# Differential attention kernel: three small steps of the pair loop stand behind later score pieces

### What is the reference?

```python
def attn(X):                      # X: 8 rows x 512 tokens x 128, 16 heads, each with two maps
    A1 = Q1 @ K1.T * scaling      # causal, softmax over keys
    A2 = Q2 @ K2.T * scaling
    O = (softmax(A1) - lam * softmax(A2)) @ V
    rms = sqrt(mean(O * O, -1) + EPS)
    return (O / rms * rms_scale * (1 - LAMBDA_INIT)) @ W_o.T
x = x + layernorm(attn(layernorm(x)))
x = x + layernorm(feed_forward(layernorm(x)))   # with iterative top-128 routing
```

### What was edited?

The output transposes move from behind score piece 1 to behind piece 2 on TensorE. On VectorE the normalisation moves from behind the maxima of piece 1 to behind those of piece 3, and the sum of squares from behind those of piece 7 to behind those of piece 6. No instruction is added or taken away.

```diff
@@ TensorE, body
-                            if j == 1 and pair_at(b, p, -2):
+                            if j == 2 and pair_at(b, p, -2):
                                 out_transpose(pair_at(b, p, -2))
                             if j in (3, 6) and prev:
                                 values(prev, j // 3 - 1)
@@ VectorE, body
                             g = j // 2
+                            if j == 6 and pair_at(b, p, -3):
+                                square_sum(pair_at(b, p, -3))
                             if j % 2 == 0:
                                 continue
-                            if g == 0 and pair_at(b, p, -2):
+                            if g == 1 and pair_at(b, p, -2):
                                 normalise(pair_at(b, p, -2))
...
-                            if g == 3 and pair_at(b, p, -3):
-                                square_sum(pair_at(b, p, -3))
```

### What did one profiled run look like?

One profiled execution on the slowest core, in us unless ns is written; L12 is line 12 of the kernel. 1 busy time (PEld: TensorE's weight loads), 2 busy tenths in 40 slices (PEclk: granted clock), 3 DMA queues, 4 the chain that ended last, 5 costly groups with the idle time before them and its releaser, 6 DMA issues. The chain is left out here.

```text
span 815.6 us, 23439 instructions
## 1 busy us (share of the span) xinstructions
PE 691.4 (85%) x7520; PEld 413.4 (51%) x7520; DVE 666.1 (82%) x1775; ACT 523.9 (64%) x1031; POOL 364.7 (45%) x949
## 2 busy tenths in 40 slices
PE   0877689999999999999999999999998692599980
PEld 0444345555555555555555555555553291177660
DVE  5666678898888888898988898889895459888947
ACT  0545316777777777787777777777776453678642
POOL 4444414555555555565656565656564730000000
PEclk9998757999999999999999999999997996899995
DMA  4699974222222222212221212122100000000003
GB/s 135 221 376 385 336 266 128 66 60 61 59 62 57 63 62 58 64 57 63 57 69 51 69 52 71 49 62 57 52 4 2 1 2 1 0 1 1 1 1 103
DMA packets 67498, 67.03 MB, mean 82 GB/s; under 512 B 10002, under 2 KB 58068, under 8 KB 67412
## 3 DMA queue, kind: packets, MB, share of 16 engines
q1 hardware_dynamic: 67412, 65.84, 25.5%
HBM read 33.17 MB, written 31.72 MB: 80 GB/s over the span
## 5 line engine op out<-in xcount | busy, mean ns | idle before, releaser
L935 DVE TENSOR_REDUCE nmax<-psum 128x1 f32<-128x512 f32 (+3 forms) x768 | 408.2, 593 | 52.6 <-PE psum L772 52.0
L905 ACT ACTIVATE probs<-psum 128x512 f32<-128x512 f32 x640 | 346.8, 597 | 136.9 <-PE psum L800 136.7
L704 POOL TENSOR_SCALAR_AFFINE_SELECT probs<-probs 128x256 f32<-128x256 f32 (+1 forms) x448 | 191.2, 447 | 192.5 <-ACT probs L905 192.4
L768 PE MATMUL psum<-k_st,q_st 48*128 48x512 bf16 (+3 forms) x1024 | 262.9, 310 | 7.2 <-DVE res L394 2.7
L800 PE MATMUL psum<-q_st,k_st 51*128 51x512 bf16 (+3 forms) x1024 | 214.2, 306 | 5.8 <-ACT probs L905 4.8
L770 PE MATMUL psum<-diag_r,diag_l 64*128 64x128 bf16 x1024 | 206.1, 223 | 0.0
L772 PE MATMUL psum<-diag_r,diag_l 64*128 64x64 bf16 x1024 | 184.4, 192 | 0.0
L817 PE MATMUL psum<-probs,v_aug 128*17 128x512 f32 (+3 forms) x2048 | 167.9, 447 | 2.3 <-POOL probs L704 2.3
L772 PEld LDWEIGHTS psum<-diag_r,diag_l 64*128 64x128 bf16 x1024 | 100.4, 98 | 42.1 <-issue 5.5
L800 PEld LDWEIGHTS psum<-q_st,k_st 51*128 51x128 bf16 x1024 | 68.8, 95 | 70.2 <-ACT probs L905 36.3
L770 PEld LDWEIGHTS psum<-diag_r,diag_l 64*128 64x128 bf16 x1024 | 98.5, 97 | 7.3 <-issue 0.3
(11 more groups left out here) (172 smaller groups left out, 822.6 us busy)
## 6 DMA issues: line engine op xcount, KB each, us to landing
q_st<-q_scratch SPq DMA_DIRECT2D x128, 96.0 KB, 2.4
k_st<-k_scratch SPq DMA_DIRECT2D x128, 96.0 KB, 2.5
q_scratch<-probs SPq DMA_DIRECT2D x16, 384.0 KB, 3.4
k_scratch<-probs SPq DMA_DIRECT2D x16, 384.0 KB, 3.1
v_scratch<-v_out SPq DMA_DIRECT2D x8, 544.0 KB, 3.7
v_aug<-v_scratch SPq DMA_DIRECT2D x64, 68.0 KB, 1.8
q_scratch<-probs SPq DMA_DIRECT2D x16, 256.0 KB, 3.1
k_scratch<-probs SPq DMA_DIRECT2D x16, 256.0 KB, 3.0
```

The lines of the kernel that those rows point to most:

```text
L704: ins = nc.gpsimd.affine_select(out=v, in_=v, compare_op=ALU.is_ge, fill=0.0, base=0, pattern=[[0, v.shape[1]], [1, P]], channel_multiplie ...
L768: nc.tensor.matmul(bank[:, a * w:(a + 1) * w], q_st[r0:r0 + KR, s, qb * P:w], k_st[r0:r0 + KR, s, 0:w], start=True, stop=False)
L905: nc.scalar.activation(probs[:, p % 2, g, j % 2], psum[:, exp_bank(p, j), :], ACT.Exp, scale=SCALE).then_inc(s_prob, 1)
L935: nc.vector.tensor_reduce(nmax[:, p % 2, qb, combos[0]:combos[-1] + 1:2], bank[:, 0:len(combos) * w].rearrange("p (a n) -> p a n", n=w), A ...
```

### What were the times without the change?

| what | value |
|---|---|
| time, median of 3 runs (lowest to highest) | 817.17 us (816.03 to 817.37) |
| the profiled execution: its time, its span | 817.36 us, 815.6 us |
| busy, share of span: PE, DVE, ACT, POOL | 85%, 82%, 64%, 45% |
| busy in 350 to 450 us: PE, DVE, ACT, POOL | 95.53, 89.45, 75.07, 58.40 us |
| granted TensorE clock in 350 to 450 us | 1.00 |
| one pair in the steady loop (output transposes at 389.71 and 397.77 us) | 8.06 us |

### Did it help?

The changed kernel takes 786.85 us (median of 4 runs, 785.1 to 789.34) against 816.7 us before (4 runs, 816.03 to 817.37).

A forecast was written before the change was run, and what follows sets the result against it. The prediction took TensorE as tightest, busy 95.53 of 100 us: 0.36 us a pair over 62 pairs is about 22 us, of which 20 us was counted after possible new waits, giving 797 us, range 789 to 811 us.

The forecast's parts named there:

- The wait for ScalarE's copy, 0.36 us a pair, goes because a piece and its tile fill it.: Before TensorE's output transposes: piece 2 and its tile, about half a microsecond of work, fill the 0.36 us gap.
- It is worth about 22 us.: Over the kernel: filling the transposes' wait saves 0.36 us a pair, 62 pairs, about 22 us.
- if nothing else takes over: Condition on the gain of about 22 us; VectorE was named next, its only gap 0.71 us of an 8.06 us pair.
- TensorE's only regular gap is that one.: TensorE in the steady loop: busy 95.53 of 100 us, its only regular gap before the output transposes, 20.4 us in all.
- The normalisation only has to let TensorE run ahead.: VectorE's order: the 0.84 us normalisation moves to where TensorE does the first values part and makes no tiles.
- The sum of squares fills VectorE's gap of 0.71 us.: On VectorE: the 0.28 us sum of squares moves into its 0.71 us gap during TensorE's second part of the values.
- Some of the gain, 2 us, is lost to new waits at the ring or at the exponentials.: Piece 3 then follows piece 0's exponential closely; possible waits there or at the ring leave 20 us of about 22 us.
- The strongest way to the other side, a late normalisation that holds up the maxima of piece 4 and TensorE at the ring.: Ring stall exceeds the wait removed, some 0.1 us a pair net, giving 823 us; chance of slower 0.09.

### Why was the prediction right in sign and too small?

The main cause of the 29.85 us is that the normalisation was taken out of a loop through TensorE, VectorE and ScalarE that set the pace of the pairs; only then did the later place of the output transposes save anything. With the normalisation alone moved the kernel took 802.93 us, with the transposes alone 818.57 us (nothing), with both 786.73 us, and the sum of squares added nothing to that (786.85 us).

The score tiles of a pair for the row maxima are numbered 0 to 11. Tile 7 is the last one ahead of the second values part, and it takes the ring bank of tile 4, so TensorE can write it only when VectorE has reduced tile 4. The loop of before, in one pair of its trace, is: output transposes start (389.71 us), normalisation starts as they end (390.38), maxima of tiles 2 to 4 start behind it (391.22) and end (392.96), TensorE's tile 7 gets its ring bank (393.02), the second values part starts (393.52), and 4.25 us later, behind ScalarE's exponentials of pieces 7 to 9 and its copy of the maxima, the next output transposes (397.77). The steps are 0.67 + 0.84 + 1.74 + 0.06 + 0.50 + 4.25 = 8.06 us, the whole pair. The row of the last maxima in it and that of tile 7's weight load, both from timelines of before:

```profile
391.22 1.74 DVE L935 TENSOR_REDUCE nmax<-psum 128x1 f32<-128x512 f32 x3
```

```profile
393.02 0.09 PEld L768 LDWEIGHTS psum<-k_st,q_st 48*128 48x128 bf16 x1
```

Three loops stood close to each other before, and the runs separate them; the fourth is the third as the change left it:

| loop | us a pair | shown by |
|---|---|---|
| transposes, normalisation, maxima of tiles 2 to 4, tile 7 | 8.06 | before; transposes moved alone, 818.57 us |
| VectorE in its own order up to tile 4, then tile 7 and back | 7.93 | normalisation only one piece later, transposes moved: 811.19 us |
| TensorE's order through the second values part (1.44 + 2.18), then ScalarE up to the copy of the maxima and back to the transposes (4.25) | 7.87 | normalisation moved alone, 802.93 us |
| the same with piece 2 and its tile ahead of the transposes (1.13 + 2.18 + 4.25) | 7.56 | both moved, 786.73 us |

Behind the maxima of piece 3 the normalisation stands behind tile 4. Nothing that frees tile 7's bank waits for it any more, so the first two loops go at once: in the changed kernel the maxima of tile 4 end at 383.87 us, and tile 7 starts 0.59 us later, at 384.46 us.

Point by point:

- *The wait for ScalarE's copy, 0.36 us a pair, goes because a piece and its tile fill it.* Right of the idle time, which fell from 22.3 to 3.3 us. But the transposes start 0.14 us behind the end of that copy as before; what is saved is the 0.31 us that piece 2 and its tile took behind them, not the 0.36 us of the gap. *It is worth about 22 us.* This is the step that failed. A condition was put in, "if nothing else takes over", but another loop had already taken over before the change: with the transposes moved alone, the idle time fell to 3.5 us and the time did not (818.57 us). The stretch behind the transposes lost 0.32 us and the one between the values parts gained 0.31 us. Beside the moved normalisation the move is worth 16.2 us.
- *TensorE's only regular gap is that one.* Wrong: TensorE also waited 0.19 us a pair at the ring, between the values parts (2.37 us before, 2.18 us after). No row of TensorE in that pair shows it as idle, since the profile models the ends of matmuls; it shows as a longer stretch for the same work. This is the missing part of the sum: 0.31 + 0.19 = 0.50 us a pair, where the prediction had 0.36 us.
- *The normalisation only has to let TensorE run ahead.* Far too small a part: it is the move that opens the rest, and 14.1 us by itself (817.0 to 802.93 us).
- *The sum of squares fills VectorE's gap of 0.71 us.* It was worth nothing: 802.93 and 802.18 us without and with it, 786.73 and 786.85 us likewise. With the transposes and the sum of squares moved and the normalisation in its old place (818.09 us) VectorE merely waited 0.22 us at the next transposes.
- *Some of the gain, 2 us, is lost to new waits at the ring or at the exponentials.* Waits at the exponentials did appear: the weight loads of pieces 1 and 2 wait 0.21 and 0.16 us for ScalarE in the changed kernel. They cost nothing, since ScalarE's copy holds up the transposes either way: with the sum of squares in its old place these two waits are absent and the time is the same (786.73 us). The stretch from the second values part to the transposes is 4.25 us before and after.
- *The strongest way to the other side, a late normalisation that holds up the maxima of piece 4 and TensorE at the ring.* It did not happen: that stretch got shorter.

VectorE has little idle time left now, busy 95.25 of 100 us in the steady loop against 89.45 us before. The stretch of 4.25 us that no run shortened goes through ScalarE: in the changed kernel it works without a break from the exponential of piece 7 (386.58 us) to the end of the copy (389.06 us), and the transposes follow at 389.20 us. That ScalarE is a part of the loop that is left is read from these rows; no run here moved one of its steps to test it.

### What carries over to other kernels?

Before a gap on the busiest engine is priced, follow the loop around one iteration: from the step behind the gap, through the engine that consumes it, to the ring bank or buffer that engine frees, and back; if the sum of those steps is the iteration, closing the gap alone moves the wait and saves nothing. When work is moved into a gap, ask whether the step behind it still starts on the same release; if so, the move is worth the work that it takes out of the path behind that step, not the length of the gap. As here, a short step that waits for another engine is better put behind the work that frees that engine's buffers, even when it shows no idle time itself. And compare the lengths of stretches with the same work in them, since busy rows of TensorE can hide a wait.

### What did the runs show of the hardware?

Rows of VectorE that follow without a break overlap by about 0.09 us here (with the transposes moved and the normalisation only one piece later, the maxima end at 388.50 us and the next instruction starts at 388.41 us). So in the kernel before, a normalisation that starts 0.04 us behind the maxima (their row ends at 390.34 us, it starts at 390.38 us) had in fact waited about 0.13 us for the transposes, though the row names no idle time. That is the whole distance between the loops of 8.06 and 7.93 us. From the end of a reduction's row to TensorE's weight load into the freed ring bank it took 0.06 us, in the kernel before (392.96 to 393.02 us) and with the transposes moved alone (393.40 to 393.46 us). From the end of ScalarE's copy to the output transposes that it releases it took 0.14 us, before (389.57 to 389.71 us) and after (389.06 to 389.20 us).
